# Neighbour stage with the weight product first, and the penalty rows made on ScalarE

## Chip, core and metric

The kernel runs on one core of a Trainium2 chip. The metric is device microseconds (us) of one execution; the median of several runs is given, and one execution is recorded by the profiler. Engines: PE is TensorE, DVE is VectorE, ACT is ScalarE, POOL is GpSimd, SP is SyncE (here it only issues transfers).

## What is computed

Two thousand and forty-eight rows of 256 features go through four stages, each `x = x + stage(layernorm(x))`: a mean over graph neighbours, a mixture of 16 experts with a shared expert, an attention over graph neighbours, and a product in fp8. Cut to the two parts that matter here:

```
mask = (adj > 0)                       # 2048 x 2048, int32 in memory
agg  = mask @ xn / max(sum(mask, axis=1), 1)
out  = relu(concat(xn @ W_self + b_self, agg @ W_nb + b_nb) @ W_comb + b_comb)
x    = x + out
...
# third stage: rows of softmax over neighbours
logits = leaky_relu(adj * (f1[:, None] + f2[None, :])) - 1e9 * (1 - mask)
```

Both weight products can be put together ahead of time (`W_self @ W_comb[:256]`, `W_nb @ W_comb[256:]`), and the product with the weights can stand on either side of the sum over neighbours.

## The kernel before, in words

The rows are cut into 16 tiles of 128. Each stage is a block of its own: every engine has its instruction list, engines wait for one another on semaphores, and between two blocks all engines meet. All order is written out by hand; no scheduler moves anything.

`mean_aggregate` (L162) is the first stage. Ahead of its loop DVE takes the statistics of all tiles (L396), PE turns W_self and W_nb (L322) and multiplies them with W_comb (L329), POOL and DVE scale x to the normalised value times 2048 (L260, L462), and ACT and DVE split it into two fp16 halves side by side, `ln16` (L289, L468), 512 columns for each of the 16 row blocks. Then the loop runs over the 16 tiles. For one tile:

- SP loads 128 rows of adj, 1 MB of int32 (L236), into one of four places.
- DVE compares with 0 and writes a bf16 mask, with the row sum as degree (L406), and from it the bf16 penalty row for the attention, 0 or -2^30 (`edges`, L409).
- PE turns the mask in 16 transposes (L340), ACT copies it out of PSUM (L295), and PE sums neighbours: 16 products, 512 columns wide, high and low half side by side (L348).
- DVE divides by the degree and adds the halves (L414 to L422); PE turns xn and agg (L356), ACT copies them (L299, L300), PE multiplies both with the joined weights in float32 (L364), DVE adds the bias (L427), adds relu to x (L431) and takes the new statistics (L436).

Behind the last adjacency tile SP writes six pieces of zero rows into slot_x in memory (L241), and its block ends when they have landed.

`mixture` (L499) is the second stage. After gating and sorting, its loop `run_tiles` goes over 16 tiles with the shared expert and 47 tiles of rows sorted by expert. For one of these, in PE's order: turn the hidden rows of the tile two back (L924), turn the next tile's rows (L857), expand with w1 (L917, L918), contract the tile two back with w2 (L939). ACT's order is: tT_out (L804), xT_out (L770), the sigmoid (L821), y_out (L811). SP loads the rows of a tile from slot_x (L634), and waits each time for POOL's `row_kept`.

The attention stage reads `edges` and adds it to the logits of a row (L1394).

## Time and profile before

| | before |
|---|---|
| median of 3 runs (lowest to highest) | 622.11 us (621.41 to 622.44) |
| profiled execution, its span | 620.1 us |
| PE busy | 490.9 us (79%) |
| DVE busy | 441.6 us (71%) |
| ACT busy | 303.4 us (49%) |
| POOL busy | 140.5 us (23%) |
| first stage ends (last DVE operation) | 137.66 us |

Only the span of the profiled execution is given by the profile, so its own time stands as 620.1 us; the median of the runs is 2.0 us above that. A line of the timeline gives the start, the duration, the engine, the line of the kernel, the operation and what it writes and reads; a line of the groups gives the busy time in all and the mean of one instruction in ns, then the idle time ahead of them. A float32 matmul appears as two records. PEclk is the granted clock as a share of 2.4 GHz. Matmuls are pipelined, so their recorded durations overlap, and the time of one is read from start to start.

### The profile page before, as it was taken

How to read it: one execution, taken by the hardware profiler on the slowest of the kernel's cores; microseconds unless marked ns; L12 is line 12 of the kernel's file. 1: busy time of each engine (PE TensorE's matmuls, PEld its weight loads, DVE VectorE, ACT ScalarE, POOL GpSimd, SP SyncE). 2: the span in 40 equal slices, each digit the busy share in tenths (PEclk: the TensorE clock that was granted, in tenths of full speed). 3: DMA queues.
4: the chain of work that ended last, by engine and by line, in shares of the span. 5: the costliest groups of instructions: out<-in, count | busy, mean ns of one | idle time of the engine just before them, and what ended most of it. 6: DMA issues, size and time to landing. Idle time of an engine off the chain costs nothing. (4 is left out here: it accounts for less than half of the span.)

```text
span 620.1 us, 10341 instructions
## 1 busy us (share of the span) xinstructions
PE 490.9 (79%) x2713; PEld 355.9 (57%) x2714; DVE 441.6 (71%) x940; ACT 303.4 (49%) x587; POOL 140.5 (23%) x240
## 2 busy tenths in 40 slices
PE   2699999979367999999999998101299999999333
PEld 2456667658343666666666665001288888888222
DVE  4988888743554667566666664296788999995797
ACT  2833343417612333444444443055788888886352
POOL 1300000002327550444444444491000000000021
PEclk9899999995557999999999999555689999999756
DMA  8745449208329630222223221712011111100004
GB/s 290 321 136 178 161 144 382 86 2 247 102 63 346 212 119 26 77 85 86 87 85 92 85 85 60 250 38 85 34 69 69 68 68 68 68 34 0 0 0 135
DMA packets 37109, 70.40 MB, mean 114 GB/s; under 512 B 4347, under 2 KB 29698, under 8 KB 34274
## 3 DMA queue, kind: packets, MB, share of 16 engines
q1 hardware_dynamic: 31226, 58.59, 28.1%
q0 software_dynamic: 3792, 10.39, 4.7%
q10 hardware_dynamic: 2072, 1.20, 0.6%
q8 instruction: 7, 0.11, 0.1%
q14 instruction: 12, 0.10, 0.1%
HBM read 40.86 MB, written 18.83 MB: 96 GB/s over the span
## 5 line engine op out<-in xcount | busy, mean ns | idle before, releaser
L917 PE MATMUL PSUM<-ARENA,SMALL 128*128 (+1 forms) x252 | 95.0, 501 | 0.0
L821 ACT ACTIVATE SMALL<-SMALL 128x192 f32<-128x192 f32 x63 | 28.7, 456 | 106.1 <-DVE SMALL L1086 106.1
L1086 DVE TENSOR_SCALAR SMALL<-PSUM,SMALL 128x192 f32<-128x192 f32 x63 | 30.1, 477 | 66.3 <-PE PSUM L918 66.3
L939 PE MATMUL PSUM<-ARENA,SMALL 97*128 (+1 forms) x252 | 72.4, 410 | 1.4 <-ACT SMALL L804 1.4
L744 POOL DMA_INDIRECT token_y<-SMALL x47 | 46.2, 982 | 97.7 <-ACT SMALL L811 97.7
L348 PE MATMUL PSUM<-ARENA 128*128 128x512 f16 x256 | 59.9, 388 | 6.1 <-DVE ARENA L468 6.1
L1324 PE MATMUL PSUM<-XLN,ARENA 128*128 128x256 f32 x256 | 61.1, 382 | 0.0
L917 PEld LDWEIGHTS PSUM<-ARENA,SMALL 128*128 128x128 f32 x252 | 44.3, 196 | 17.8 <-issue 1.5
L939 PEld LDWEIGHTS PSUM<-ARENA,SMALL 97*128 97x128 f32 x252 | 43.4, 192 | 16.1 <-issue 12.6
L1324 PEld LDWEIGHTS PSUM<-XLN,ARENA 128*128 128x128 f32 x256 | 46.5, 192 | 5.3 <-issue 0.2
L1311 PE MATMUL PSUM<-CONST,ARENA 128*128 128x128 f32 x256 | 36.9, 280 | 12.4 <-ACT ARENA L1245 12.4
L348 PEld LDWEIGHTS PSUM<-ARENA 128*128 128x128 bf16 x256 | 25.4, 100 | 34.5 <-issue 8.2
L857 PE MATMUL PSUM<-CONST,SMALL 128*128 128x128 f32 x158 | 35.6, 314 | 8.3 <-DMA SMALL<-XLN 6.3
L770 ACT ACTIVATE SMALL<-PSUM 128x256 f32<-128x256 f32 x79 | 29.6, 375 | 22.9 <-PE PSUM L857 22.8
L1409 DVE SCALAR_TENSOR_TENSOR ARENA<-ARENA,SMALL 128x2048 f32<-128x2048 f32 x16 | 37.5, 2345 | 2.9 <-ACT ARENA L1239 2.8
L1311 PEld LDWEIGHTS PSUM<-CONST,ARENA 128*128 128x128 f32 x256 | 31.0, 145 | 14.5 <-issue 12.6
L1548 POOL TENSOR_TENSOR ARENA<-ARENA 128x512 f32<-128x512 f32 x1 | 1.4, 1377 | 167.0 <-DVE ARENA L1684 167.0
L299 ACT ACTIVATE ARENA<-PSUM 128x256 f32<-128x256 f32 x16 | 6.1, 384 | 67.1 <-PE PSUM L356 67.1
L406 DVE TENSOR_SCALAR_CACHE_REDUCE ARENA<-ARENA 128x2048 bf16<-128x2048 int32 x16 | 36.5, 2280 | 0.5 <-DMA ARENA<-adj 0.5
L1394 DVE CUSTOM_DVE_ANT_0 ARENA<-ARENA 128x2048 f32<-128x2048 f32 x16 | 36.6, 2287 | 0.0
L1303 PE MATMUL PSUM<-CONST,SMALL 128*128 128x128 f32 x32 | 6.4, 390 | 37.6 <-DVE SMALL L1372 37.6
L1245 ACT ACTIVATE ARENA<-ARENA,SMALL 128x2048 f32<-128x2048 f32 x16 | 32.1, 2008 | 6.9 <-DVE ARENA L1409 6.5
(259 smaller groups left out, 1094.2 us busy)
## 6 DMA issues: line engine op xcount, KB each, us to landing
ARENA<-adj SPq DMA_DIRECT2D x16, 1024.0 KB, 4.8
ARENA<-EDGES SPq DMA_DIRECT2D x16, 512.0 KB, 2.9
slot_x<-ARENA SPq DMA_DIRECT2D x6, 1032.0 KB, 13.1
ARENA<-L_ffn_expert_w SPq DMA_DIRECT2D x4, 1536.0 KB, 12.6
SMALL<-slot_x SPq DMA_DIRECT2D x47, 129.0 KB, 2.1
ARENA<-token_y SPq DMA_DIRECT2D x8, 512.0 KB, 6.8
ARENA<-L_ffn_expert_w SPq DMA_DIRECT2D x4, 768.0 KB, 14.9
X<-x SPq DMA_DIRECT2D x4, 512.0 KB, 7.6
```

The lines of the kernel that those rows point to most:

```text
L348: last = nc.tensor.matmul(ps_agg[s], maskT[:, s, j, :], ln16[:, j, :], start=(j == 0), stop=(j == NJ - 1))
L406: nc.vector.tensor_scalar(mask[:, s], adj_in[:, stage], 0.0, 0.0, ALU.is_gt, ALU.add, accum_out=col(deg, stage)).then_inc(mask_ready, 1)
L744: nc.gpsimd.indirect_dma_start(out=token_y, out_offset=bass.IndirectOffsetOnAxis(ap=y_row[:, m % 4], axis=0), in_=y_out[:, m % 4], in_offs ...
L857: last = nc.tensor.transpose(ps_x[s][:, k, :], rows_[:, k * P:(k + 1) * P], identity)
L917: nc.tensor.matmul(ps_h[s], xT[:, s, k, :], of_expert(w1, e, k), start=(k == 0), stop=False)
L939: last = nc.tensor.matmul(ps_y[s], tT[0:rows_, s, k, :], of_expert(w2, e, k, rows_), start=(k == 0), stop=(k == KI - 1))
L1086: nc.vector.tensor_scalar(gate[:, s], h[:, :, 0], c(3), c(5), ALU.min, ALU.max).then_inc(S["swi"], 1)
L1245: nc.scalar.activation(p_row[:, s], l_row[:, s], ACT.Exp, bias=minus[:, s:s + 1], accum_out=col(total, i)).then_inc(S["p_ready"], 1)
L1311: last = nc.tensor.transpose(bank[c][:, b * P:(b + 1) * P], p_row[:, s, j * P:(j + 1) * P], identity)
L1324: nc.tensor.matmul(ps_sum[s], pT[:, c, here], plain[:, j], start=(j == 0), stop=False)
L1394: nc.vector.tensor_tensor_reduce(out=s_row[:, s], in0=f2, in1=edge_in[:, s], scale=1.0, scalar=-3.0e38, op0=ALU.add, op1=ALU.max, accum_ou ...
L1409: nc.vector.scalar_tensor_tensor(out=l_row[:, s], in0=s_row[:, s], scalar=col(f1_high, i), in1=l_row[:, s], op0=ALU.add, op1=ALU.max).then ...
```

## The change

First stage. The host hands the adjacency over turned inside each tile (`adj_t`), W_self and W_nb turned, and the biases as columns. Ahead of the loop each tile is normalised on ACT, turned on PE, and multiplied with both joined weights: `z` (the self part with the bias) and `y`, the neighbour part, which ACT and DVE split into two fp16 halves after a scale taken from the norm of the weights. A column of ones stands behind the low half. In the loop DVE compares the turned adjacency straight into `maskT`; PE sums high and low half into the same 256 columns, and the ones give the degree in column 257. DVE divides, adds z, adds relu to x.

Second stage. The penalty rows are no longer made in the first stage. The adjacency is read a second time, in 32 halves of 128 x 1024, and ACT makes `edges` from it by relu(2^30 - 2^30 adj), one half in three of four steps of the tiles sorted by expert. The sign of the penalty is now positive and the attention subtracts it.

```diff
-            def turn_mask(i, s):
-                pe.wait_ge(mask_ready, i + 1)
-                for j in range(NJ):
-                    last = nc.tensor.transpose(ps_mask[s][:, j, :], mask[:, s, j * P:(j + 1) * P], identity16)
...
-                    last = nc.tensor.matmul(ps_agg[s], maskT[:, s, j, :], ln16[:, j, :], start=(j == 0), stop=(j == NJ - 1))
+            def project(t, s):
+                pe.wait_ge(xnT_ready, t + 1)
+                if t >= 2:
+                    pe.wait_ge(low_ready, t - 1)
+                    pe.wait_ge(z_ready, t - 1)
+                for k in range(KD):
+                    nc.tensor.matmul(ps_self[s], xnT[:, s, k, :], w_both[:, k, 0:D], start=(k == 0), stop=(k == KD - 1))
+                    last = nc.tensor.matmul(ps_nb[s], xnT[:, s, k, :], w_both[:, k, D:2 * D], start=(k == 0), stop=(k == KD - 1))
+                last.then_inc(projected, 1)
...
+            for t in range(NT):
+                project(t, t % 2)
+                if t + 2 < NT:
+                    turn(t + 2, t % 2)
+
+            def sum_neighbours(i, s):
                 pe.wait_ge(mask_ready, i + 1)
+                if not (isinstance(i, int) and i < 2):
+                    pe.wait_ge(out_ready, i - 1)
                 for j in range(NJ):
+                    nc.tensor.matmul(ps_agg[s], maskT[:, s, j, :], y16[:, j, D:2 * D + 1], start=(j == 0), stop=False)
+                    last = nc.tensor.matmul(ps_agg[s][:, 0:D], maskT[:, s, j, :], y16[:, j, 0:D], start=False, stop=(j == NJ - 1))
                 last.then_inc(agg_summed, 1)
...
+            def split(t, s):
+                dve.wait_ge(projected, t + 1)
+                nc.vector.tensor_tensor(z[:, t], ps_self[s], bias, ALU.add).then_inc(z_ready, 1)
+                dve.wait_ge(high_ready, t + 1)
+                nc.vector.tensor_tensor(y16[:, t, D:2 * D], ps_nb[s], y16[:, t, 0:D], ALU.subtract).then_inc(low_ready, 1)
...
             def make_mask(i, s, stage, landed):
                 dve.wait_ge(adj_landed[stage], landed)
-                nc.vector.tensor_scalar(mask[:, s], adj_in[:, stage], 0.0, 0.0, ALU.is_gt, ALU.add,
-                                        accum_out=col(deg, stage)).then_inc(mask_ready, 1)
-                nc.vector.tensor_scalar(at(edges, i), mask[:, s], 1.0, -NO_EDGE, ALU.subtract, ALU.mult
+                nc.vector.tensor_scalar(maskT[:, s].rearrange("p j q -> p (j q)"), adj_in[:, stage], 0.0, None, ALU.is_gt
+                                        ).then_inc(mask_ready, 1)
...
+            first_stats(0)
+            spread(0)
+            first_stats(1)
+            invert(0)
+            spread(1)
+            dve.wait_ge(norm_summed, 1)
...
+            def step(i, stage, landed):
                 s = stage % 2
+                dve.wait_ge(agg_summed, i + 1)
+                make_mask(i + 2, s, (stage + 2) % STAGES, landed)
+                finish(i, s)
+                new_stats(i)
...
+                    if q < EDGE_STAGES:
+                        c = (g - (NT // 4 + 1)) * EDGE_STAGES + (q + 1)
+                        sp.wait_ge(S["edges_made"], c + 1)
+                        sp.dma_start(adj_in[:, (q + 1) % EDGE_STAGES], at2(adj_halves, c)
+                                     ).then_inc(adj_landed[(q + 1) % EDGE_STAGES], 16)
...
+            def make_edges(c, stage, landed, wanted):
+                if wanted:
+                    act.wait_ge(adj_landed[stage], landed)
+                    nc.scalar.activation(at(edge_halves, c), adj_in[:, stage], ACT.Relu, bias=no_edge[:, 0:1], scale=-NO_EDGE
+                                         ).then_inc(S["edges_made"], 1)
```

```order
L419 TENSOR_SCALAR SMALL<-PSUM,SMALL 128x256
L422 SCALAR_TENSOR_TENSOR SMALL<-PSUM,SMALL 128x256
L400 ISA x2
L400 TENSOR_SCALAR SMALL<-X,CONST 128x256
L427 TENSOR_TENSOR SMALL<-PSUM,SMALL 128x256
L431 ISA
L431 SCALAR_TENSOR_TENSOR X<-SMALL,X 128x256
L406 TENSOR_SCALAR ARENA,SMALL<-ARENA 128x2048
L408 REGISTER_ALU
L409 ISA
L409 TENSOR_SCALAR EDGES<-ARENA 128x2048
```

The same place now; the mask is the first operation of the step, and reads and writes EDGES, which holds the stage's working buffers:

```order
L429 TENSOR_SCALAR EDGES<-EDGES 128x2048
L434 TENSOR_SCALAR SMALL<-PSUM,SMALL 128x1
L436 ISA
L437 RECIPROCAL SMALL<-SMALL 128x1
L438 REGISTER_ALU
L439 ISA
L439 SCALAR_TENSOR_TENSOR SMALL<-PSUM,SMALL,XLN 128x256
L442 ISA
L442 SCALAR_TENSOR_TENSOR X<-SMALL,X 128x256
L447 ISA
L447 BN_STATS CONST<-X 128x6
```

Four 256-wide operations and one 2048-wide one are gone from the step, and the wait for the sum now stands ahead of the mask.

ACT in the loop over the tiles sorted by expert, one step of the kernel before (sigmoid, y_out, tT_out, xT_out):

```order
L821 ACTIVATE SMALL<-SMALL 128x192
L811 ACTIVATE SMALL<-PSUM,SMALL 128x256
L804 ACTIVATE SMALL<-PSUM 96x256
L769 REGISTER_ALU
L770 ACTIVATE SMALL<-PSUM 128x256
```

The same place now, on a step that makes a half of a penalty row:

```order
L823 ACTIVATE SMALL<-SMALL 128x192
L813 ACTIVATE SMALL<-PSUM,SMALL 128x256
L837 REGISTER_ALU
L838 ISA
L838 ACTIVATE EDGES<-XLN,CONST 128x1024
L806 ACTIVATE SMALL<-PSUM 96x256
L771 REGISTER_ALU
L772 ACTIVATE SMALL<-PSUM 128x256
```

The 1024-wide activation has come between y_out and tT_out. PE's rows of this loop are the same in both kernels.

## Rows read from the trace of the kernel before

**Rows 1.** Busy time by stage: PE, PEld, DVE, ACT, POOL, clock, DMA, GB/s
```profile
30.00:138.00 108.00, 104.98 (x672) 69.07 (x670) 85.28 (x175) 36.81 (x47) 0.00 (x0) 0.98 0.43 156
203.00:391.00 188.00, 182.70 (x772) 113.42 (x770) 113.41 (x297) 78.57 (x223) 76.92 (x159) 0.99 0.29 89
```

**Rows 2.** Timeline, PE, one neighbour tile (start, duration, operation)
```profile
76.26 3.62 PE L348 MATMUL PSUM<-ARENA 128*128 128x512 f16 x16
...
79.71 1.89 PE L364 MATMUL PSUM<-SMALL,ARENA 128*128 128x256 f32 x8
...
81.44 1.06 PE L340 MATMUL PSUM<-CONST,ARENA 128*128 128x128 bf16 x16
...
82.33 0.61 PE L356 MATMUL PSUM<-CONST,SMALL 128*128 128x128 f32 x4
...
82.77 2.54 PE L348 MATMUL PSUM<-ARENA 128*128 128x512 f16 x11
```

**Rows 3.** Timeline, PE and ACT, one tile sorted by expert
```profile
249.82 1.13 PE L939 MATMUL PSUM<-ARENA,SMALL 97*128 x4
...
250.99 0.47 ACT L811 ACTIVATE SMALL<-PSUM,SMALL 128x256 f32<-128x256 f32 x1
...
251.36 0.37 ACT L804 ACTIVATE SMALL<-PSUM 96x256 f32<-96x256 f32 x1
...
252.88 1.13 PE L939 MATMUL PSUM<-ARENA,SMALL 97*128 x4
```

**Rows 4.** Timeline, PE, twelve f16 products of the attention stage
```profile
504.28 0.27 PE L1327 MATMUL PSUM<-XLN,ARENA 128*128 128x256 f16 x1
...
505.59 1.04 PE L1311 MATMUL PSUM<-CONST,ARENA 128*128 128x128 f32 x8
```

**Rows 5.** Groups of instructions, DVE, small operations: busy us, mean ns
```profile
L416 DVE RECIPROCAL SMALL<-SMALL 128x1 f32<-128x1 f32 x16 | 2.6, 164 | 0.6
L422 DVE SCALAR_TENSOR_TENSOR SMALL<-PSUM,SMALL 128x256 f32<-128x256 f32 x16 | 7.7, 484 | 0.6
L431 DVE SCALAR_TENSOR_TENSOR X<-SMALL,X 128x256 f32 x12 | 5.1, 426 | 2.0 <-DVE SMALL L427 1.3
```

**Rows 6.** Groups, DVE, one-source operations; last: L1664, ns min/median/max
```profile
L406 DVE TENSOR_SCALAR_CACHE_REDUCE ARENA<-ARENA 128x2048 bf16<-128x2048 int32 x16 | 36.5, 2280 | 0.5 <-DMA ARENA<-adj 0.5
L409 DVE TENSOR_SCALAR EDGES<-ARENA 128x2048 bf16 x12 | 8.3, 694 | 1.8 <-DVE ARENA L406 1.1
L1664 DVE TENSOR_SCALAR ARENA<-ARENA x5: 426/694/1635, 588.8 to 610.1; 128x1024 int32<-128x1024 int32 x3, 128x512 int32<-128x512 int32 x2
```

**Rows 7.** Start of the kernel: timeline, and windows (PE busy, clock, DMA, GB/s)
```profile
10.73 2.80 DVE L396 BATCH_NORM_STATS2 CONST<-X 128x6 f32<-128x256 f32 x8 [1.71 <-DMA X<-x]
...
29.84 5.67 PE L348 MATMUL PSUM<-ARENA 128*128 128x512 f16 x16 [6.10 <-DVE ARENA L468]
...
19.00:22.00 3.00, 3.00 (x17) 1.00 1.02 431
...
28.00:29.80 1.80, 0.00 (x0) 0.00 (x0) 1.80 (x7) 1.80 (x2) 0.00 (x0) 0.50 0.00 0
```

**Rows 8.** Groups of instructions, ACT: busy us, mean ns
```profile
L1239 ACT ACTIVATE ARENA<-ARENA,SMALL 128x2048 f32<-128x2048 f32 x16 | 32.1, 2008 | 1.3 <-DVE SMALL L1394 1.2
L1251 ACT ACTIVATE ARENA<-PSUM 128x512 f32<-128x512 f32 x32 | 17.3, 593 | 2.0 <-PE PSUM L1311 2.0
L289 ACT ACTIVATE ARENA<-X,SMALL x16 | 8.0, 586 | 0.0
```

**Rows 9.** End of the first stage: SP's queue, a window, DVE's last operation
```profile
92.03 3.45 SPq L241 DMA_DIRECT2D slot_x<-ARENA  x6
...
110.00:121.00 11.00, 11.00 (x73) 1.00 0.15 63
...
136.92 0.74 DVE L436 BATCH_NORM_STATS2 CONST<-X 128x6 f32<-128x256 f32 x2
```

**Rows 10.** DMA issues: KB each, median us from issue to landing
```profile
SMALL<-slot_x SPq DMA_DIRECT2D x47, 129.0 KB, 2.1
```

More of the change, by code:

```diff
@@ L172, in mean_aggregate @@
[L172 to L178 removed]
+    YW = 2 * D + 2
+    work = Region(mem["EDGES"], mem["EDGES"].shape[1])
+    adj_in = work.take(I32, STAGES, N)
+    y16 = work.take(FP16, NT, YW)
+    maskT = work.take(BF16, 2, NJ, P)
@@ L285, in _ @@
-            act.wait_ge(slope_ready, 1)
-            with act.Fori(0, NT // 4) as g:
-                for u in range(4):
-                    t = g * 4 + u
-                    nc.scalar.activation(at(ln16, t)[:, 0:D], at(x, t), ACT.Identity, bias=col(offset, t), scale=col(slope, t)
-                                         ).then_inc(high_ready, 1)
-            def mask_out(i, s):
-                act.wait_ge(turned, i + 1)
-                nc.scalar.activation(maskT[:, s], ps_mask[s], ACT.Copy).then_inc(maskT_ready, 1)
@@ new lines, in root, with normalise @@
+            def root(c):
+                act.wait_ge(var_ready, c + 1)
+                nc.scalar.activation(var[:, chunk(c)], var[:, chunk(c)], ACT.Sqrt).then_inc(sd_ready, 1)
+            def normalise(t, s):
+                act.wait_ge(offset_ready, t // XCHUNK + 1)
+                if t >= 2:
+                    act.wait_ge(x_turned, t - 1)
+                nc.scalar.activation(xn[:, s], x[:, t], ACT.Identity, bias=col(offset, t), scale=col(rstd, t)
+                                     ).then_inc(xn_ready, 1)
@@ new lines, in _ @@
+            act.wait_ge(w_summed, 1)
+            nc.scalar.activation(squares, ps_w[0], ACT.Square, accum_out=norm_part[:, 0:1]).then_inc(squared, 1)
+            act.wait_ge(w_summed, 2)
+            nc.scalar.activation(w_both[:, :, 0:D], ps_w[1].rearrange("p (k d) -> p k d", d=D), ACT.Copy).then_inc(w_ready, 1)
+            root(1)
+            act.wait_ge(norm_ready, 1)
+            nc.scalar.activation(norm[:, 0:1], norm[:, 0:1], ACT.Sqrt).then_inc(norm_root, 1)
+            turned_out(0, 0)
@@ new lines, in _ @@
+            act.wait_ge(scale_ready, 1)
+            nc.scalar.activation(w_both[:, :, D:2 * D], ps_w[0].rearrange("p (k d) -> p k d", d=D), ACT.Copy,
+                                 scale=y_scale[:, 0:1]).then_inc(w_ready, 1)
+            root(2)
+            normalise(2, 0)
+            turned_out(1, 1)
+            normalise(3, 1)
+            root(3)
+            high_half(0, 0)
+            for t in range(2, NT):
+                turned_out(t, t % 2)
+                if t + 2 < NT:
+                    normalise(t + 2, t % 2)
+                high_half(t - 1, 1 - t % 2)
@@ L390, in _, with first_stats @@
             chain = Chain(dve, dve_chain)
[L391 to L393 removed]
+            link = chain.link
+            def first_stats(c):
                 dve.wait_ge(x_in[c], 16)
```

398 lines of the change are left out of this document (178 added, 220 removed).

## The prediction

> **What bounds the kernel now.** I read the busy time by stage first, then one tile of each of the two loops that the change touches in the timeline, then the groups of instructions for prices. In the neighbour stage (30 to 138 us) PE is busy 104.98 of 108 us at a granted clock of 0.98 (2.4 GHz nearly throughout), and in the expert tiles (203 to 391 us) 182.70 of 188 us at 0.99 [rows 1]. The reader is to see that both are bound by PE, so that only fewer or shorter matmuls, or a new stall, can move the time there. One neighbour tile lasts 82.77 - 76.26 = 6.51 us on PE [rows 2]: 3.45 for the sixteen 512-wide products (76.26 to 79.71), 1.73 for the four float32 products of the combination (79.71 to 81.44), 0.89 for the sixteen mask transposes (81.44 to 82.33), 0.44 for the four float32 transposes. An expert tile lasts 252.88 - 249.82 = 3.06 us [rows 3]; ACT ends its copy (L804) 1.15 us before PE's next L939 wants it. That 1.15 us is the room in which the new ScalarE work has to fit.
>
> **The change in the neighbour loop.** Mask transposes, the transposes of xn and agg and the combination leave the loop: 0.89 + 0.44 + 1.73 = 3.06 us. What stays are 32 products a tile, 257 and 256 columns wide, where there were 16 of 512. PE streams twelve 256-wide f16 products, each with its own weight load, in 505.59 - 504.28 = 1.31 us, 0.109 us each [rows 4]; 32 are 3.49 us, plus one column each for sixteen: 3.50 us a tile. Doubling the weight loads costs nothing, since the load lies beside the product before it, in that row too. So PE's floor is 16 x 3.50 = 56.0 us.
>
> DVE must keep pace. A step is now one mask, two one-column operations, two 256-wide SCALAR_TENSOR_TENSOR and one BN_STATS. The small ones are 2 x 0.17, 0.48, 0.43 and about 0.43 [rows 5], with some 0.2 us between them 1.9 us. The mask (int32 in, bf16 out, 2048 wide, now without a sum) is not in the trace. Below it stands bf16 in and out at 0.694 us, above it the same comparison with the sum at 2.280 us [rows 6]. An int32 TENSOR_SCALAR of 512 took 0.426 and of 1024 in the median 0.694 us, a slope of 0.52 ns an element; carried on to 2048 it is 1.23 us. I take 1.23, since those rows share int32, SBUF on both sides and no sum. DVE's step is then 3.1 us and lies beside PE's 3.5. The mask of tile i+2 is made right after the sum of tile i ends, 3.5 us before PE wants it, and the PSUM bank that PE wants back is read 1.23 + 0.34 + 0.5 = 2.1 us after that: neither is late.
>
> The Trainium skill (VectorE: DVE Perf Modes, What auto-detection actually checks) says that a one-source operation between SBUF and SBUF takes the two-port mode whatever its type, and four a cycle only with 16-bit tensors. By that the mask would be two a cycle, as the int32 rows are; by the row with the sum alone it would be one a cycle, the first rival below.
>
> ACT's copies of masks, xn and agg leave the loop with nothing behind them. The adjacency moves in the same 16 pieces of 1 MB; at the 431 GB/s [rows 7] that the DMA reaches, one is 2.4 us, under 3.5.
>
> **The change ahead of the loop.** Before, PE's first sum starts at 29.84 us [rows 7]. Now all sixteen tiles go first through two float32 transposes (0.22) and four float32 256-wide products (1.73, [rows 2]): 1.95 us a tile. ACT beside it has one scaling of at most 0.59 [rows 8] and two copies of 0.37 [rows 3], 1.33 us, DVE two of about 0.45; PE bounds. The start: x lands in quarters, the third at 10.73 us [rows 7]; the weights land with it, I take 9.5 us for the first two. Two weight products of 1.73 end at 13.0; their squares, the root and the scale go PE, DVE, ACT, DVE, ACT in turn, and DVE puts four BN_STATS (1.4) between; the scaled weight is ready at about 16.1, PE's transposes and bias products end about then too, so projection starts at 16.2. After two tiles (20.1) PE waits for DVE's first subtraction, and DVE has ahead of it two more rounds of statistics: seven small operations of some 0.2 us with their waits (1.5) and four BN_STATS (1.4, [rows 7]) in each: from 15.4 us on 0.45 + 1.5 + 1.4 + 0.45 + 1.5 + 0.4 + 0.45 = 6.15, so its first pair ends at 22.5. Fourteen tiles from 22.6, the last two without transposes, end at 49.5; the last high half and subtraction take 1.1. The sum starts at 50.6, 20.8 later than before. Bounds of this start: 46 if DVE is never late, 58 if the clock falls in the gap, as it did to 0.50 in the gap before 29.84 [rows 7], and half-speed products follow for a while.
>
> **The end of the stage.** 50.6 + 56.0 = 106.6, and 1.9 us of DVE for the last tile: 108.5, against 136.92 + 0.74 = 137.66 [rows 9]. Something else is nearly as late: the zero rows for slot_x. SP issues them behind the last adjacency tile, at 92.03, and the transfers end at about 110 + 0.15 x 11 = 111.7, 19.7 us later [rows 9]. Now that point is after mask 11, at 50.6 + 10 x 3.5 + 1.3 + 0.5 = 87.4, so they end at 107.1, 1.4 us ahead of DVE. That is the next limit under the stage: a faster neighbour loop would not be seen. Gain of the stage 137.66 - 108.5 = 29.2 us.
>
> **The penalty rows beside the expert tiles.** 32 activations, 128x1024 int32 in, bf16 out. ACT took 2.008 us for 2048 and 0.593 for 512 [rows 8]; between them 1024 is 1.07 us, and that is the value I take, with 0.59 and 2.01 as bounds. They sit between y_out (L811) and tT_out (L804) on three tiles of four. The loop from one L939 to the next becomes 1.17 (249.82 to 250.99) + 0.37 + 1.07 + 0.37 + 0.05 = 3.03 us against 3.06 [rows 3]: it just fits. With a register instruction or two I give it 0.02 us a time, 0.7 us in all. Below nothing it can't go, since PE has the same matmuls. No table load is added: no such instruction stands in the new part of the order. SP now waits between two row loads until ACT has made an edge half of three or four tiles back, which is done before the wait on row_kept that holds the next load anyway. The load goes out about one tile, 3.06 us, ahead of its use and lands in 2.1 [rows 10]; the 0.5 MB half ahead of it in the queue is 1.2 us at 431 GB/s, but goes out a good 1 us earlier. That leaves under 1 us of cover, and gone, it would cost up to that on two tiles of four. Adding is replaced by subtracting in attention, in the same instruction: nothing.
>
> The Trainium skill (ScalarE: Activation LUTs, Rules for kernel authors) says relu belongs on VectorE. By the rows it agrees on price: two halves on ACT are 2.1 us where DVE's L409 took 0.69. Were all the 34 us of ACT on the path, the time would rise by 34; the room in [rows 3] says they are not.
>
> **Sum.** -29.2 + 0.7 = -28.5 us on a span of 620.1; the median of the runs is 622.11, 2.0 above it. 622.1 - 28.5 = 593.6 us.
>
> **Rivals.**
> 1. The mask runs one element a cycle, 2.28 us. DVE's step is 2.28 + 1.9 = 4.1 to 4.2 us and DVE takes PE's place as the bound: 0.65 x 14 = 9 us more, about 603. For it: the only row with int32 in and bf16 out; against: that row has a sum.
> 2. The start is worse: weights land at 11 us, or the clock falls while PE waits. Three to seven us more, 597 to 601. For it: the clock row of 0.50; against: the wait foreseen is 2.5 us only, and at 19 to 22 us the clock was still 1.00 [rows 7].
> 3. ACT's piece doesn't fit by a little: each 0.1 us over is 3.2 us; at 1.3 us it is 8 us more, about 601.
> 4. Slower than before: int32 input at half ACT's rate. 2.0 us a half is 0.9 over the room, 32 x 0.9 = 29 us, about 623. It decides from a half of about 1.95 us. Against: nothing but that no row has int32 into ACT; I give it little because int32 cost DVE nothing [rows 6].
> 5. The sum is not shorter: products one behind the other in one bank. At 0.125 us a product instead of 0.109 the 512 cost 8 us more; the f16 row is just such a chain, so little speaks for it.
>
> **Chances.** Forecast 0.58 (589 to 598); rival 1 0.16; rival 2 0.12; rival 3 0.08; rival 4 0.03; rival 5 0.03. A measurement of this kernel tells 0.2%, 1.2 us, from no change. Faster is all but rival 4 and the worst of the others: 0.95, same 0.01, slower 0.04. For 8 in 10 I take in rivals 1 to 3: 588 to 605.
>
> **What would show it.** The first 257-wide product near 50 us, 3.5 us from tile to tile, the mask near 1.2 us, DVE idle 0.4 us a tile for PE; the stage over at 108 to 109 with DMA busy to 107; a penalty activation of 1.07 us, the expert tile still 3.06. It would be wrong if the mask took 2.2, if PE showed idle time before L939, or if the first projections ran at 0.5.

## The result, and the profile after

| | before | after |
|---|---|---|
| median (lowest to highest) | 622.28 us (621.41 to 623.86, 4 runs) | 607.58 us (607.25 to 607.93, 4 runs) |
| ratio to before | | 0.9767, 95% interval 0.975 to 0.9784 |
| span of the profiled execution | 620.1 us | 605.6 us |
| first stage ends (last DVE operation) | 137.66 us | 108.12 us |
| end of the fourth expansion to the end of the last (12 shared tiles and all 47 sorted by expert) | 180.85 us | 198.07 us |

The kernel is 14.7 us faster; forecast were 28.5, with 588 to 605 us as range. The direction was right and the time was 2.6 us outside the range. Read by stage, the difference of the spans (-14.5) is: first stage -29.3 to the start of the second, from there through the gating to the end of the fourth expansion -1.3, the expansions behind it +17.2, everything behind them -1.1. So one half of the forecast came in nearly to the microsecond, and the other half, priced at 0.7 us, cost 17.2.

The windows of the kernel after (columns as in [rows 1]); the last stretch answers to the second row there:

```profile
0.00:30.00 30.00, 20.89 (x93) 17.39 (x95) 17.87 (x69) 12.58 (x33) 3.21 (x12) 1.00 0.78 290
50.00:108.00 58.00, 56.22 (x512) 49.65 (x512) 43.30 (x94) 0.00 (x0) 0.00 (x0) 1.00 0.77 290
203.00:391.00 188.00, 159.58 (x644) 96.54 (x643) 98.42 (x255) 104.30 (x231) 67.72 (x140) 0.94 0.54 176
```

In the neighbour loop PE is busy 56.22 us with its 512 products, at 2.4 GHz. In the last stretch PE stands idle over 28 us of 188 (part of that lies behind the last tile), where it was 5 before, and the DMA share is 0.54.

**The first stage.** From the timeline: PE's wait after two projected tiles, its first sums, and DVE's last operation:

```profile
21.94 0.67 PE L346 MATMUL PSUM<-SMALL 128*128 128x256 f32 x2 [0.68 <-DVE EDGES L404]
49.94 0.28 PE L367 MATMUL PSUM<-EDGES 128*128 128x257 f16 x1 [0.94 <-DVE EDGES L404]
...
50.17 0.27 PE L367 MATMUL PSUM<-EDGES 128*128 128x257 f16 x1
...
107.69 0.43 DVE L447 BATCH_NORM_STATS2 CONST<-X 128x6 f32<-128x256 f32 x1
```

DVE's mask, as a group over 50 to 108 us (busy us, mean ns, idle ahead of it):

```profile
L429 DVE TENSOR_SCALAR EDGES<-EDGES 128x2048 bf16<-128x2048 int32 x14 | 17.2, 1227 | 6.6 <-PE PSUM L368 6.4
```

The sum starts at 49.94 us and two products are 0.23 us apart (50.17 - 49.94), the mask takes 1.227 us, DVE waits 6.4 us for PE in fourteen tiles (0.46 each), and the stage ends at 108.12.

**The tiles sorted by expert.** Before, each expansion started 3.06 us behind the last one ([rows 3]). After, that is so up to tile 21 (tiles 0 to 15 are the shared ones, 16 to 62 those sorted by expert; the rolled loop of four tiles a pass begins at 22). From there the distance of each start of L932 from the one before, worked out from the timeline, is:

```
tile      20   21   22   23   24   25   26   27   28   29   30   31   32   33  ... and so on to 61
after   3.06 3.06 6.99 5.18 3.36 3.92 3.16 3.06 3.32 3.90 3.15 3.06 3.33 3.90
```

Two different losses stand there: one stall at tiles 22 and 23, 6.05 us over 2 x 3.06, and a pattern of 3.15, 3.06, 3.33, 3.90 that repeats, 11.34 us over 38 tiles. Together 17.4 us.

The stall at tile 22, in PE's timeline, and the rows of ACT (L838 is the penalty piece) and of SP's queue beside it (L627 loads a tile's rows, L657 an edge half):

```profile
225.88 0.38 PE L939 MATMUL PSUM<-CONST,SMALL 128*96 128x128 f32 x2
228.83 0.69 PE L872 MATMUL PSUM<-CONST,SMALL 128*128 128x128 f32 x2 [2.56 <-DMA SMALL<-slot_x]
230.22 2.92 PE L932 MATMUL PSUM<-ARENA,SMALL 128*128 x4 [0.70 <-ACT SMALL L772]
...
223.36 1.14 ACT L838 ACTIVATE EDGES<-XLN,CONST 128x1024 bf16<-128x1024 int32 x1
...
219.65 0.33 SPq L627 DMA_DIRECT2D SMALL<-slot_x  x1
224.67 0.35 SPq L657 DMA_DIRECT2D XLN<-adj_halves  x1
225.26 1.26 SPq L627 DMA_DIRECT2D SMALL<-slot_x  x2
```

PE wants the next tile's rows at about 226.3 and gets them at 228.83. SP issued that row load only at 225.26, because the load of an edge half stands ahead of it in SP's list, and that waited for ACT's first piece, which began at 223.36 and took 1.14. Behind the stall the four products of L932 take 2.92 us in place of the usual 1.46. The granted clock is 0.78 on average in the wait itself (226.3 to 228.8 us) and 0.50, or 1.2 GHz, from 228.8 to 233.2, so it had fallen before the two transposes ran. That is another 1.5 us and the slower step behind it.

One pass of the pattern, in PE's timeline:

```profile
335.57 0.38 PE L939 MATMUL PSUM<-CONST,SMALL 128*96 128x128 f32 x2
335.79 0.38 PE L872 MATMUL PSUM<-CONST,SMALL 128*128 128x128 f32 x2
336.80 1.55 PE L932 MATMUL PSUM<-ARENA,SMALL 128*128 x4 [0.63 <-issue]
...
344.94 1.13 PE L954 MATMUL PSUM<-ARENA,SMALL 97*128 x4 [0.21 <-ACT SMALL L806]
```

The second wait (0.21) is the one that I had thought of: contraction waits for ACT's eviction of tT. The first is three times as long and has no releaser, "issue": no semaphore that the profile knows held PE. Ahead of L932 and of L954 PE's own instruction list reads the number of the tile's expert from SBUF into a register (L961). That line in the stretch 235 to 365 us, of the kernel before (L946) and of after (duration ns min/median/max):

```profile
L946 PEldq TENSOR_LOAD <-SMALL x82: 294/302/487, 236.5 to 364.3; - x82
```

```profile
L961 PEldq TENSOR_LOAD <-SMALL x76: 297/302/805, 237.7 to 363.1; - x76
```

A lookup takes 0.30 us and there are two a tile, before as after; the median is the same, the longest one is 0.8 us in place of 0.5. Before, they were never seen in the time. And in the kernel after the slow ones stand at the stalls: each of the nine waits on issue has a lookup of 0.58 to 0.81 us that begins 1.2 to 1.5 us before its expansion. For the wait at 336.80 (in 335 to 337 us, ns min/median/max):

```profile
L961 PEldq TENSOR_LOAD <-SMALL x2: 303/480/657, 335.5 to 337.0; - x2
```

And ACT over two tiles of that pass:

```profile
335.82 0.45 ACT L813 ACTIVATE SMALL<-PSUM,SMALL 128x256 f32<-128x256 f32 x1
336.18 1.14 ACT L838 ACTIVATE EDGES<-XLN,CONST 128x1024 int32 x1
337.22 0.36 ACT L806 ACTIVATE SMALL<-PSUM 96x256 f32<-96x256 f32 x1
337.48 0.36 ACT L772 ACTIVATE SMALL<-PSUM 128x256 f32<-128x256 f32 x1
339.43 0.46 ACT L823 ACTIVATE SMALL<-SMALL 128x192 f32<-128x192 f32 x1 [1.58 <-DVE SMALL L1101]
```

The piece stands right ahead of the two evictions that PE waits for. Behind them ACT has nothing to do for 1.6 us.

### The profile page after: what moved, and what is told of

It is laid out like the page before. It is cut to its first block and busy times, and to the rows that moved or that the text cites. A ratio compares the mean times of both kernels' runs of the same rounds, so it can differ in the third digit from the quotient of the medians.

```text
span 605.6 us, 10259 instructions
## 1 busy us (share of the span) xinstructions
PE 473.7 (78%) x2667; PEld 359.4 (59%) x2668; DVE 405.3 (67%) x897; ACT 309.0 (51%) x606; POOL 135.6 (22%) x234
## 5 line engine op out<-in xcount | busy, mean ns | idle before, releaser
L932 PE MATMUL PSUM<-ARENA,SMALL 128*128 (+1 forms) x252 | 97.0, 509 | 6.5 <-issue 5.8
L954 PE MATMUL PSUM<-ARENA,SMALL 97*128 (+1 forms) x252 | 71.7, 407 | 3.5 <-ACT SMALL L806 3.5
L932 PEld LDWEIGHTS PSUM<-ARENA,SMALL 128*128 128x128 f32 x252 | 44.4, 196 | 27.2 <-issue 11.0
L367 PE MATMUL PSUM<-EDGES 128*128 128x257 f16 x256 | 56.2, 273 | 0.9 <-DVE EDGES L404 0.9
L368 PE MATMUL PSUM<-EDGES 128*128 128x256 f16 x256 | 56.2, 272 | 0.0
L954 PEld LDWEIGHTS PSUM<-ARENA,SMALL 97*128 97x128 f32 x252 | 43.2, 191 | 19.1 <-issue 15.7
L1326 PEld LDWEIGHTS PSUM<-CONST,ARENA 128*128 128x128 f32 x256 | 31.0, 145 | 14.5 <-issue 12.6
L838 ACT ACTIVATE EDGES<-XLN,CONST 128x1024 int32 (+1 forms) x32 | 36.4, 1137 | 0.0
L1342 PE MATMUL PSUM<-XLN,ARENA 128*128 128x256 f16 x128 | 34.9, 273 | 0.0
```

Of the source, the lines that this page charges most:

```text
L367: nc.tensor.matmul(ps_agg[s], maskT[:, s, j, :], y16[:, j, D:2 * D + 1], start=(j == 0), stop=False)
L368: last = nc.tensor.matmul(ps_agg[s][:, 0:D], maskT[:, s, j, :], y16[:, j, 0:D], start=False, stop=(j == NJ - 1))
L838: nc.scalar.activation(at(edge_halves, c), adj_in[:, stage], ACT.Relu, bias=no_edge[:, 0:1], scale=-NO_EDGE).then_inc(S["edges_made"], 1)
L932: nc.tensor.matmul(ps_h[s], xT[:, s, k, :], of_expert(w1, e, k), start=(k == 0), stop=False)
L954: last = nc.tensor.matmul(ps_y[s], tT[0:rows_, s, k, :], of_expert(w2, e, k, rows_), start=(k == 0), stop=(k == KI - 1))
L1326: last = nc.tensor.transpose(bank[c][:, b * P:(b + 1) * P], p_row[:, s, j * P:(j + 1) * P], identity)
```

## The experiments

Four suspects: the length of ACT's piece where it stands (theory 1), SP's edge wait between two row loads (theory 2), the 16 MB of edge halves themselves (theory 3), and the lookups in PE's instruction list (theory 4). All runs were taken beside runs of the kernel before (medians 621.5 to 622.3 us); all ratios are to it. In each profile I took the same two numbers as above: what tiles 22 and 23, and what tiles 24 to 61, take over 3.06 us each. They are of one execution, which in f1_relu_in_gap was the slowest of the four (607.37 us) and in g1_first_earlier and e2_short_relu the fastest (598.58 and 598.93), so small differences between kernels in the last two columns mean nothing.

| kernel | piece on ACT | bytes of a load | lookups | median us | ratio (95%) | tiles 22, 23 | tiles 24 to 61 |
|---|---|---|---|---|---|---|---|
| after | 1.14, old place | 512 KB | yes | 607.58 | 0.9767 (0.9750 to 0.9784) | 6.05 | 11.34 |
| e1_no_edges | none | none | yes | 590.38 | 0.9495 (0.9471 to 0.9518) | 0.00 | 0.00 |
| e2_short_relu | 0.30, old place | 512 KB | yes | 600.17 | 0.9651 (0.9627 to 0.9676) | 2.54 | 7.12 |
| e3_three_loads | 1.14, old place | three in all | yes | 601.66 | 0.9659 (0.9638 to 0.9679) | 0.62 | 9.19 |
| e4_no_lookup | 1.14, old place | 512 KB | no | 595.83 | 0.9588 (0.9544 to 0.9632) | 2.85 | 1.97 |
| e5_quarter_loads | 0.30, old place | 128 KB | yes | 593.05 | 0.9525 (0.9483 to 0.9566) | 2.47 | 0.00 |
| e7_short_no_lookup | 0.30, old place | 512 KB | no | 593.93 | 0.9532 (0.9492 to 0.9572) | 1.70 | 0.10 |
| f1_relu_in_gap | 1.14, gap | 512 KB | yes | 603.55 | 0.9700 (0.9659 to 0.9742) | 1.03 | 15.25 |
| g1_first_earlier | as f1 | 512 KB | yes | 601.82 | 0.9691 (0.9648 to 0.9734) | 0.57 | 7.94 |
| f2_gap_pe8 | as f1 | 512 KB | yes | 599.44 | 0.9659 (0.9595 to 0.9724) | 0.94 | 8.04 |
| e6_gap_quarter | 1.14, gap | 128 KB | yes | 590.01 | 0.9490 (0.9458 to 0.9521) | 0.08 | 0.00 |
| h1_ten_early | 1.14, gap | ten early, 22 x 512 KB | yes | 593.57 | 0.9558 (0.9523 to 0.9594) | 0.23 | 3.97 |
| h2_ten_early_pe8 | as h1 | as h1 | yes | 594.10 | 0.9566 (0.9523 to 0.9608) | 0.12 | 3.17 |
| h3_ten_early_old_place | 1.14, old place | as h1 | yes | 599.11 | 0.9643 (0.9609 to 0.9676) | 0.62 | 9.41 |
| h4_two_parts | 1.14, gap | ten early, 44 x 256 KB | yes | 589.67 | 0.9504 (0.9451 to 0.9557) | 0.00 | 1.09 |

### No edges

```diff
-            sp.dma_start(adj_in[:, 0], adj_halves[0]).then_inc(adj_landed[0], 16)
-                    if q < EDGE_STAGES: ...
             def make_edges(c, stage, landed, wanted):
-                if wanted:
+                if False:
```

> The kernel after, without the edge halves in the second stage: neither their 32 loads (and SP's waits ahead of them) nor ScalarE's 32 rectifications of 1.14 us. The penalty rows of the third stage are then left over bytes of the first stage, which leaves out part of the computation. It gives the whole price of that half of the change. The tiles sorted by expert (from the fourth to the last expansion) took 180.85 us before and 198.07 after. If all of the difference comes from the edge work, they take 181 us here and the time is 590 to 591 us. If part of it comes from something that stayed (another alignment of code, the clock after a shorter first stage), the time stays above 593 us.

Measured: 590.38 us, every tile at 3.06. The whole loss of 17.2 us is the price of the penalty rows, and the other half of the change alone would have been 31.7 us faster than before. ACT over one tile of this kernel shows where its room is:

```profile
320.11 0.46 ACT L815 ACTIVATE SMALL<-SMALL 128x192 f32<-128x192 f32 x1 [1.71 <-DVE SMALL L1093]
320.47 0.46 ACT L805 ACTIVATE SMALL<-PSUM,SMALL 128x256 f32<-128x256 f32 x1
320.83 0.37 ACT L798 ACTIVATE SMALL<-PSUM 96x256 f32<-96x256 f32 x1
321.09 0.37 ACT L764 ACTIVATE SMALL<-PSUM 128x256 f32<-128x256 f32 x1
323.17 0.46 ACT L815 ACTIVATE SMALL<-SMALL 128x192 f32<-128x192 f32 x1 [1.70 <-DVE SMALL L1093]
```

All of its idle time lies in one piece, 1.70 us, between the eviction of the turned rows (L764) and the sigmoid (L815). The new piece had been put at a place where ACT has no gap. The kernel before has the same gap, 1.50 us:

```profile
253.50 0.46 ACT L821 ACTIVATE SMALL<-SMALL 128x192 f32<-128x192 f32 x1 [1.50 <-DVE SMALL L1086]
```

In the kernels that leave penalties out and read the rest from old bytes (this one, e2, e5 and e7) POOL also clears the free part of EDGES at the start; that this costs nothing here is seen at the first expansion, at 153.69 us against 153.64 after.

### The piece, the loads and the lookups, one by one

The short rectification:

```diff
-                    nc.scalar.activation(at(edge_halves, c), adj_in[:, stage], ACT.Relu, ...
+                    nc.scalar.activation(at(edge_halves, c)[:, 0:16], adj_in[:, stage, 0:16], ACT.Relu, ...
```

> All loads of edge halves and SP's waits stay, but ScalarE rectifies 16 of the 1024 columns of each, about 0.2 us instead of 1.14 (the other penalties are left over bytes: part of the computation is left out). Theory 1, ScalarE's piece is too long for its step: with it gone the steps of 3.33 and 3.96 us fall to 3.06 and only SP's late row loads remain, 594 to 597 us. Theory 2, the stall of 5.4 us at the start comes from SP, which waits for ScalarE's first rectification between two row loads: it stays nearly whole, since only 1 us of the wait is the rectification. Theory 3, the 16 MB of edge halves slow the row loads and the reads of the expert's number: the 3.96 us steps stay with PE waiting on issue, and the time is 600 to 605 us.

Three loads only:

```diff
-            sp.dma_start(adj_in[:, 0], adj_halves[0]).then_inc(adj_landed[0], 16)
+            for s in range(EDGE_STAGES):
+                sp.dma_start(adj_in[:, s], adj_halves[s]).then_inc(adj_landed[s], 16)
...
-                    if q < EDGE_STAGES: ...
-                    act.wait_ge(adj_landed[stage], landed)
+                    act.wait_ge(adj_landed[stage], 16)
```

> ScalarE's 32 rectifications stay whole, but only the first three halves are loaded, ahead of the loop, and read again and again; SP neither waits for edges nor loads more (most penalties are made from the wrong rows, so part of the computation is left out). Theory 1 (ScalarE too long): steps of 3.33 us and of 3.96 us stay, only the stall of 5.4 us at the start may go, 601 to 603 us. Theories 2 and 3 (SP's order, the traffic): both the stall and the 3.96 us steps go, and what is left is 0.2 to 0.3 us per group of four steps, 592 to 595 us.

No lookup:

```diff
-                return pe.value_load(tile_expert[0:1, n - NT:n - NT + 1] ...
+                return 0
```

> The kernel after with TensorE taking expert 0's weights for every tile instead of reading the number of the tile's expert from SBUF twice per step (the result is that of a wrong expert: that lookup is left out). Theory 4, TensorE's sequencer loses its lead at a late wait and the lookup of 0.3 us then stands in the open: the waits put down to issue (0.9 to 1.1 us at every fourth expansion) go, the step falls from 3.96 to about 3.3 us, and the time to 599 to 602 us, with the steps of 3.33 us unchanged. If the 3.96 us step is instead ScalarE's debt paid off, or a late row, its wait only changes its name and the time stays at 606 to 608 us.

Measured: 600.17, 601.66 and 595.83 us. The first two show that neither half of the new work is innocent and that they don't add up: loads without a long piece cost 7.1 us in tiles 24 to 61, the piece without loads 9.2, both 11.3. In both, PE waits on issue ahead of one expansion in four or five. The waits of PE in the stretch 235 to 365 us (us in total, times, longest), first of the kernel with the short piece, then of the one with three loads, then without lookups:

```profile
PE PSUM L933 <- issue: 3.9, 8, 0.6
```

```profile
PE PSUM L925 <- issue: 3.1, 9, 0.4
PE PSUM L947 <- ACT SMALL L799: 2.6, 10, 0.7
```

```profile
PE PSUM L954 <- ACT SMALL L806: 1.2, 2, 0.6
```

The longest wait of the second and of the third kernel lies behind the last expansion, out of the tiles counted. Without the lookups, but with all loads and the piece in its old place, the wait on issue is gone, and of 11.3 us 2.0 are left, nearly all of it (1.5) on the third tile of a pass. So my expectation for theory 4 was too cautious: also of what the third tile of a pass lost, 2.7 us, nearly half was the lookups'. The edit takes out more than the read: with a fixed expert the operations on PE's registers that follow the read (0.15 us at L961) and make the addresses of the weights (76 at L932 and 78 at L954 in the stretch) are gone too. So "the lookups" stands here and below for the read with the work that hangs on it, and no run parts the two. The reading that fits: a late tT stops PE's instruction list at its wait, the list's lead over the array is gone, and then the two lookups of 0.30 us or more stand in the open until the lead is made up again. The table shows the first and the last of that; the lead itself is in no row.

The stall at tile 22 tells theory 2 apart from the others: it stays with the short piece (2.54), without lookups (2.85), and goes with SP's waits (0.62 with three loads).

### The bytes

Each load of the kernel with the short piece cut to a quarter, number and waits kept:

```diff
-                        sp.dma_start(adj_in[:, (q + 1) % EDGE_STAGES], at2(adj_halves, c)
+                        sp.dma_start(adj_in[:, (q + 1) % EDGE_STAGES, 0:PART], at2(adj_halves, c)[:, 0:PART]
```

> The kernel with the short rectification, and each load of an edge half moves 256 of its 1024 columns (128 KB instead of 512; part of the computation is left out, as there). Number of loads, SP's waits and order are the same. It took 600.2 us with whole loads, against 590.4 with none. Theory 3 (the bytes): most of the 9.8 us goes, 591 to 594 us. Theory 2 (SP's order and waits): the stall at the start (2.4 us) and the others stay, 598 to 600 us. Between the two: the start stays and the stalls of every fourth tile go, 593 to 595 us.

Measured: 593.05 us, tiles 24 to 61 all at 3.06, tiles 22 and 23 still 2.47 over. A clean split, and the one that lay between the two theories: the stall at the start is SP's order, and with a short piece all the rest is bytes. And with whole loads, the short piece and no lookups (the two edits above together):

> All whole loads of edge halves and SP's waits, the short rectification (16 of 1024 columns), and TensorE takes expert 0's weights without reading the expert's number (lookups and most penalties left out). With lookups this took 600.2 us. If the bytes act through TensorE's reads of that number, every fourth-step stall is gone and only the stall at the 22nd tile (2.4 us) is left: 591 to 594 us. If they act on the row loads or otherwise, the stalls stay and the time is 598 to 600 us.

Measured: 593.93 us, 0.10 us over in tiles 24 to 61 against 7.12 with lookups. The bytes of the edge halves act through PE's lookups (with the register work that hangs on them); past the entry of the loop the row loads still come in time with a short piece on ACT. The median lookup is no longer with them (303 ns, with none 302), the longest is (in 235 to 365 us, of the kernel without edges and of that with whole loads and the short piece):

```profile
L953 PEldq TENSOR_LOAD <-SMALL x77: 296/302/368, 234.9 to 351.8; - x77
```

```profile
L962 PEldq TENSOR_LOAD <-SMALL x78: 297/303/636, 236.2 to 360.6; - x78
```

Counted in the trace over the same stretch, 12 of the 78 lookups take 0.4 us or more with whole loads and the short piece, 1 of 80 with quarter loads, none of 77 without edges. But with only three loads in all it is 6 of 79 as well, and the lookups just ahead of that kernel's nine waits on issue take only 0.35 to 0.40 us: there PE's list is held by the piece, and less than in the kernel after is enough. So "a few lookups are slowed by the transfers" is what the rows fit, not all of the 7.1 us in rows.

### The place

```diff
                 if more:
                     xT_out(1 - s, (S["ex_turned"], n + 2), S["exT_ready"])
+                if not isinstance(n, int) and (q - 2) % 4 < EDGE_STAGES:
+                    ...
+                    make_edges(...)
                 act.wait_ge(S["swi"], n * 4 + 1)
...
                     y_out_copy(n - 2, s, (q - 2) % 4, ...)
-                if not isinstance(n, int) and (q - 2) % 4 < EDGE_STAGES:
-                    ...
-                    make_edges(...)
```

> The kernel after with one thing moved: ScalarE's rectification of an edge half stands behind the eviction of the turned rows (ahead of the wait for the gate), not behind the scaled result. In the kernel without edges ScalarE is idle 1.70 us at that place and at no other, and the piece takes 1.14. Theory 1 in the form 'wrong place, not too long': the 3.33 us steps go to 3.06, and the price of the edges falls from 17.2 us to that of the loads alone, about 9 us as with the short rectification, 597 to 600 us. SP's edge waits also end 2.5 us sooner, so the stall at the start may fall from 5.4 to 2.4 us or less. Rival: ScalarE's total (2.02 + 1.14 = 3.16 us in a step of 3.06) decides, not the place; then every group of four still has a step of 3.3 us and the time is 603 to 607 us.

Measured: 603.55 us (602.51 to 607.37), more than 597 to 600 and less than after. The 3.33 us tiles are gone as said, the stall at tile 22 fell to 1 us, but the loop got worse stalls of another kind (15.25 us in the profiled execution, which was the slowest of the four). The waits of PE in 210 to 365 us:

```profile
PE PSUM L872 <- DMA SMALL<-slot_x: 3.9, 5, 1.2
PE PSUM L932 <- ACT SMALL L772: 3.7, 6, 0.6
PE PSUM L932 <- issue: 1.7, 4, 0.5
```

One of the stalls in its timeline:

```profile
316.59 0.44 PE L872 MATMUL PSUM<-CONST,SMALL 128*128 128x128 f32 x2 [1.24 <-DMA SMALL<-slot_x]
317.62 2.92 PE L932 MATMUL PSUM<-ARENA,SMALL 128*128 x4 [0.59 <-ACT SMALL L772]
```

Now row loads are late: they landed in 2.1 to 4.7 us (median 3.3) between 300 and 330 us, against a median of 2.1 before [rows 10]. SP, no longer held by ACT, puts an edge half out behind each of three row loads in a row, and the windows of one microsecond show what that does (DMA share and GB/s are the last two columns):

```profile
311.00:312.00 1.00, 1.00 (x6) 0.83 (x6) 0.79 (x2) 0.42 (x2) 0.65 (x3) 1.00 0.93 295
314.00:315.00 1.00, 1.00 (x6) 0.83 (x6) 0.74 (x2) 0.43 (x2) 0.78 (x3) 1.00 0.93 322
316.00:317.00 1.00, 0.41 (x2) 0.20 (x2) 0.42 (x2) 0.00 (x0) 0.54 (x1) 1.00 0.99 190
```

A tile with an edge half moves 512 + 129 + 128 KB in 3.06 us, and the DMA share is 0.83 from 310 to 317 us. Two of the five stalls on a row load were followed by an expansion at half clock or near it (2.62 us at tile 28, 2.92 at tile 48), the three shorter ones (0.32 to 0.66 us) weren't. The Trainium skill (DMA: Bandwidth & Descriptors, Issuing engines are not separate DMA queues) says that transfers started by different engines all run on the same 16 DMA engines and interleave. By it another queue for the edge halves would not help; here SP starts both kinds of load, so no run shows it.

Two kernels beside it:

```diff
-                elif isinstance(n, int) and NT + 4 <= n < NT + 6:
-                    make_edges(n - NT - 4, n - NT - 4, 16, True)
+                elif isinstance(n, int) and n in (NT + 3, NT + 5):
+                    make_edges((n - NT) // 4, (n - NT) // 4, 16, True)
```

> As the kernel before in this list, and the first rectification stands one tile earlier (tile 19 rather than 20), since SP waits for it between the row loads of tiles 22 and 23. Theory 2 (SP's order makes the stall at the start): the stall at the 22nd tile goes whole, 2 to 2.5 us less than without this. If the stall came from the traffic of the first loads or from the entry of the loop, nothing changes.

```diff
-            run_tiles(pe, step)
+            run_tiles(pe, step, 8)
```

> The rectification in the gap, and TensorE's loop over the tiles sorted by expert written out for eight tiles instead of four (five passes instead of ten; the other engines as they were). What waits on 'issue' is one expansion in four, at the loop's edge or one tile ahead of it. If it is the edge of the loop that cannot be hidden when loads keep the DMA engines busy, those stalls of 0.5 to 0.9 us come half as often, 2.5 to 4 us less than with four. If the stall belongs to the lookups or to the bytes alone, the number of stalls and the time stay.

Measured: 601.82 us (598.58 to 604.21) and 599.44 us (597.82 to 604.76). The ranges of the three overlap, so no order among them is shown. The earlier first piece took 0.46 us off the stall at tile 22 (1.03 to 0.57), not 2: the gap had already taken most of it. The time of the kernel with eight tiles a pass can't tell either way, since its median is 4.1 us below that of f1_relu_in_gap and their intervals overlap. Its stalls can: there were still eight tiles of over 3.3 us (22, 28, 32, 36, 42, 46, 52, 56), against nine in g1_first_earlier and twelve in f1_relu_in_gap, and six of the eight are not at an edge of a pass (22, 30, 38, 46, 54). So the edge of the loop isn't the cause of most of them.

The place by itself, without the bytes (the moved piece and the quarter loads together):

> The rectification in ScalarE's gap, whole, 1.14 us each, but each load brings 256 of the 1024 columns (the rest of a penalty row is made from old bytes: part of the computation is left out). It takes the bytes out of the kernel with the gap, which took 603.6 us and had stalls of 1.2 to 2.2 us at every fourth or eighth tile. Theory: the place of the piece is now free and all that is left is the traffic: all steps 3.06 us, 590 to 593 us. Rival: the piece in the gap is not free (it holds up the sigmoid), then steps stay above 3.06 us and the time is 595 us or more.

Measured: 590.01 us, every tile from 24 on at 3.06. With a quarter of the bytes, thirty-two pieces of 1.14 us in the gap cost nothing.

### Spreading the loads

DMA stands nearly idle in the gating part of the second stage, and EDGES is empty there. Ten halves are loaded into its far end at that point and rectified in ten shared tiles; 22 come later, one in two tiles, in two places of XLN.

```diff
+            for c in range(EARLY):
+                sp.dma_start(early_in[:, c], adj_halves[c]).then_inc(early_landed, 16)
             sp.wait_ge(S["xln_ready"], NT)
...
-                    if q < EDGE_STAGES:
-                        c = (g - (NT // 4 + 1)) * EDGE_STAGES + (q + 1)
-                        sp.wait_ge(S["edges_made"], c + 1)
+                    if q % 2 == 0:
+                        c = g * 2 + (EARLY - 9 + q // 2)
+                        sp.wait_ge(S["edges_made"], c - 1)
```

> The rectification in the gap, and the loads spread: ten halves are loaded at the head of the second stage, where the DMA engines stand idle from 128 to 150 us (share 0.17 and less), into the part of EDGES that is still free, and rectified in the gap of ten shared tiles; the 22 others come one in two tiles sorted by expert instead of three in four. If the stalls are the loads' burst (about 770 KB per 3.06 us step where an edge half falls, DMA share 0.8 to 1.0), most of them go: 590 to 595 us, below both kernels. If any whole half of 512 KB in a step exposes PE's lookups or a row load, the stalls come two in four steps and the time stays near 598 to 602 us. A risk: the early loads put off the sending of rows and the first shared tile.

> The same with TensorE's loop written out for eight tiles. If the loads still expose TensorE's loop edge, it is 1 to 3 us below the kernel with ten early halves; if no stall is left there, the two are equal within 1 us.

> Ten halves early and 22 later, but ScalarE's piece where the kernel after has it, behind the scaled result and ahead of the eviction of tT. It tells whether the place still matters when the piece comes in every second step and ScalarE has a step to recover in: if the loss of 0.3 us per group came from three pieces in a row, it is gone and the time equals that of the gap; if each piece costs TensorE's lead, it is 3 to 6 us above.

Measured: 593.57, 594.10 and 599.11 us. The windows of the kernel after, and then of h1_ten_early, in the stretch where the ten go:

```profile
128.00:136.00 8.00, 3.09 (x16) 2.98 (x14) 2.91 (x9) 6.51 (x13) 0.90 (x1) 0.50 0.17 39
136.00:144.00 8.00, 1.66 (x13) 1.50 (x14) 7.45 (x18) 1.72 (x3) 3.77 (x5) 0.50 0.01 2
```

```profile
128.00:136.00 8.00, 2.62 (x13) 2.51 (x13) 3.19 (x9) 6.54 (x12) 1.36 (x2) 0.50 1.04 376
136.00:144.00 8.00, 2.14 (x25) 1.97 (x26) 7.48 (x17) 1.25 (x3) 3.31 (x5) 0.50 0.78 317
```

They fit into the hole and hold up nothing. Eight tiles a pass changed nothing, though waits on issue were left in both kernels. The old place costs 5.5 us more (the intervals, 0.9523 to 0.9594 and 0.9609 to 0.9676, don't meet) though ACT now has a tile to recover in: 9.4 us are lost in the loop, as with three loads in all. So it is not three pieces in a row that hurt; one is enough to make tT late.

Last, each later half in two loads of 256 KB, one behind each row load:

```diff
-                        sp.dma_start(adj_in[:, 1 - q // 2], at2(adj_halves, c)).then_inc(adj_landed[1 - q // 2], 16)
+                    sp.dma_start(adj_in[:, stage, part], at2(adj_halves, c)[:, part]).then_inc(adj_landed[stage], 16)
```

> The kernel with ten early halves and the rectification in the gap (593.6 us), each later half loaded as two of 256 KB, one behind each row load, instead of 512 KB behind every second one. If the burst decides, the remaining stalls (some 3 to 4 us over the 38 tiles of the loop) fall by half or more: 590.5 to 592.5 us. If the bytes in all or the number of transfers decide, the time stays within 1 us of 593.6 or rises.

Measured: 589.67 us (589.02 to 594.55). The waits of PE in 203 to 391 us:

```profile
PE PSUM L996 <- DMA CONST<-L_gnn_b: 4.9, 1, 4.9
PE PSUM L962 <- ACT SMALL L812: 1.4, 2, 0.7
PE PSUM L940 <- issue: 0.6, 1, 0.6
```

The loads (KB each, median us from issue to landing):

```profile
XLN<-adj_halves SPq DMA_DIRECT2D x44, 256.0 KB, 2.9
SMALL<-slot_x SPq DMA_DIRECT2D x47, 129.0 KB, 2.1
```

Rows land in 2.1 us again (3.1 in the kernel after), one wait on issue is left, and the loop loses 1.1 us. This kernel leaves nothing out, and no difference from the one without edges is shown (0.9504 against 0.9495, intervals overlapping). Against h1_ten_early the medians differ by 3.9 us, but the intervals overlap and one of its four executions took 594.55, so that the smaller loads alone are better is likely and not shown. Against the kernel after it is: 0.9451 to 0.9557 against 0.9750 to 0.9784.

## Why the prediction was half right

- **The neighbour loop: right.** 0.109 us a product forecast, 0.23 / 2 = 0.115 and 0.11 in the rows; PE busy 56.22 us for the sixteen tiles, 56.0 forecast. The mask at 1.23 us was 1.227, so rival 1 falls, and so does rival 5. DVE had 0.46 us a tile to spare; forecast were 0.4.
- **Ahead of the loop: right.** Projection from 17.11 us (16.2 forecast), the wait for DVE's first pair up to 21.94 (22.6), the sum from 49.94 (50.6). One slip stands in the working: 15.4 + 6.15 is 21.55 and not 22.5, and with it the sum would have been forecast for 49.6, still 0.3 us from the measured start. The clock stayed at 1.00, so rival 2 falls.
- **The end of the stage: right.** 108.12 against 108.5. The zero rows were nearly as late as said: the DMA share is 0.37 in 107 to 108 us and nothing behind.
- **The piece of ACT: the failed step.** "The loop from one L939 to the next becomes 3.03 us against 3.06: it just fits", and with it the price of 0.02 us a time. The piece took 1.137 us, not 1.07, so rival 4 falls, but with 1.137 the same sum is 3.10, over the bound. In the trace three pieces in a row start 3.18 and 3.14 us apart, and PE waits 0.2 to 0.24 us ahead of the contraction, the idle time that the prediction had named as a sign of being wrong. The Trainium skill (ScalarE: Activation LUTs, Rules for kernel authors) gives about 0.3 us and 0.83 ns an element, which makes an estimate of 1.15 us for 1024 columns. The trace agrees, with 0.296 us for 16 columns (e2_short_relu) and 1.137 for 1024. But the size isn't the main thing. The sum asked whether ACT's loop fits a tile. It had to ask what stands right behind the new piece, and what PE's list does once it is held: the 0.2 us wait makes the lookups visible. The piece in this place costs 9.2 us with no loads in the loop (e3_three_loads), and nothing in the gap (e6_gap_quarter). The row that says so stood in the trace of before, as ACT's idle time of 1.50 us ahead of the sigmoid; I had used the room of 1.15 us ahead of PE's next contraction, all of it.
- **SP's waits and the loads: the second failed step.** "Done before the wait on row_kept that holds the next load anyway" is true for the loop once it runs, and false for its entry: SP waits from the fourth half on for pieces that ACT only makes at tiles 20 and 21. That was 2.5 us, and 6.05 with the piece itself, the turned rows and the tile at half clock. And the bytes had been priced as a transfer ahead of a row load, at under 1 us of cover. They cost 7.1 us even with a short piece (e2_short_relu), and that through PE's lookups (e7_short_no_lookup, 0.10), which no line of the prediction mentions. "Below nothing it can't go, since PE has the same matmuls" was true and beside the point: the same matmuls had two reads of 0.30 us hidden under them.
- **Rival 3 was the closest.** "Each 0.1 us over is 3.2 us" gives 607.6 us only for 0.44 us over; measured were 0.1. It named the place and not the multiplier. Its own sum was off as well: a piece of 1.3 us makes the chain 3.26, which is 0.20 over and 6.4 us, not 8.
- **What stays open:** how a busy DMA holds up PE's list. With the bytes the longest lookup grew from 0.37 to 0.64 us, and one expansion in four or five waited. The rows show which reads were slow and that they stand just ahead of the waits, but not why a read of SBUF is slow at that moment, nor whether the read alone or the register work behind it has to go. It isn't the loading of instructions: the page of the kernel after counts 22 packets of that kind in the whole execution. When the clock falls is open too: PE stood idle 2.63 us at tile 22 in e4_no_lookup and the clock stayed at 1.00, where it fell in a wait of 2.56 us in the kernel after.

## What to carry to other kernels

Adding work to an engine that has idle time is a question of place first: look for where its idle time lies, and put the piece there, not where the sum of a step still fits. Where an engine's instruction list reads registers from memory, a short wait can cost a multiple of itself (in e3_three_loads about 2 us of waits for ACT went with 9.2 us lost). And transfers that are small on average should be spread: into a stretch where DMA is idle, which is shown here, and in smaller pieces, which is likely (256 KB in place of 512 beside row loads of 129).

## What was not expected of the hardware

- Reading one int32 from SBUF into a register of PE took 0.302 us in the median and up to 0.8 us when edge halves were in flight; two of them a tile are free at 3.06 us a tile, and with the register work behind them they cost up to 9.4 us (11.34 - 1.97) when the list is held and DMA is busy.
- The granted clock fell to half in or behind a stall of 2.56 + 0.70 us in the kernel after, and again behind one of 1.24 + 0.59 us in f1_relu_in_gap (2.92 us for four products that take 1.46). It did not fall in e4_no_lookup, with 2.63 us of idle time at the same tile, so the length of the stall alone doesn't tell.
- An int32 input in SBUF costs ACT nothing that shows: 0.296 us for 16 columns and 1.137 for 1024 make an estimate of 1.99 us for 2048, and 2048 columns of float32 took 2.008 [rows 8]. The line drawn in the prediction gave 0.07 us less for 1024; its lower end, 0.593 us for 512, was read from PSUM, where the two rows from SBUF make an estimate of 0.71.
